# Moving a bucket sort from the edge stage into the hops of a graph kernel, with ten dense blocks in place of nine

**Trace summary.** One profiled execution on the slowest core, in us unless ns is written; L12 is line 12 of the kernel. 1 busy time (PEld: TensorE's weight loads), 2 busy tenths in 40 slices (PEclk: granted clock), 3 DMA queues, 4 the chain that ended last, 5 costly groups with the idle time before them and its releaser, 6 DMA issues.

```text
span 1283.8 us, 33819 instructions
## 1 busy us (share of the span) xinstructions
PE 947.8 (74%) x10024; PEld 758.3 (59%) x10025; DVE 1005.2 (78%) x4471; ACT 445.8 (35%) x1273; POOL 681.3 (53%) x717
## 2 busy tenths in 40 slices
PE   2666666698999995436877887788777878888750
PEld 1565665477888884224655666566666656666540
DVE  7988888766545563577989898989888898989857
ACT  1555555511000232001343443333343334334436
POOL 5000000293000445777777777777777777777741
PEclk9899999899999997555688878787787788778965
DMA  3000000000000122734555555556555655556511
GB/s 90 1 0 0 0 0 0 1 2 1 1 2 3 46 56 63 233 107 138 174 167 162 163 172 158 166 157 173 159 170 156 173 160 159 170 149 195 167 56 51
DMA packets 90276, 128.42 MB, mean 100 GB/s; under 512 B 32997, under 2 KB 52633, under 8 KB 90137
## 3 DMA queue, kind: packets, MB, share of 16 engines
q0 software_dynamic: 26112, 71.34, 19.3%
q1 hardware_dynamic: 64025, 55.35, 14.7%
HBM read 119.87 MB, written 6.75 MB: 99 GB/s over the span
## 4 chain that ended last, share of the span: by engine, by line
PE 36%; DVE 26%; POOL 19%; issue 14%; DMA 2%; DVEq 2%; ACT 2%; ACTq 0%; SPq 0%; POOLq 0%
POOL region L819 19%; PE bank L1625 14%; DVE stage L915 5%; PE bank L1563 4%; DVE PQ L1255 3%; DVE t L1188 3%; PE bank L1565 2%; PE bank L1714 2%; PE bank L1727 2%; PE bank L1667 2%; PE bank L1663 2%; PE bank L1754 1%; DVE aggT L915 1%; DMA region<-src_split,region 1%; PE bank L1705 1%
## 5 line engine op out<-in xcount | busy, mean ns | idle before, releaser
L819 POOL DMA_INDIRECT region<-src_split,region x544 | 559.9, 1029 | 167.4 <-issue 163.0
L1625 PE MATMUL bank<-U,region 128*128 128x256 f16 (+1 forms) x1875 | 227.4, 276 | 12.4 <-DVE U L1049 6.9
L1625 PEld LDWEIGHTS bank<-U,region 128*128 128x128 fp8e4 x1875 | 183.7, 99 | 44.9 <-DVE t L1084 6.0
L1188 DVE SCALAR_TENSOR_TENSOR t<-bank,vec 128x128 f32<-128x128 f32 x544 | 124.7, 284 | 76.2 <-PE bank L1667 75.7
L1705 PE MATMUL bank<-U,region 128*128 128x128 f16 x468 | 108.0, 253 | 101.1 <-DVE PQ L1255 100.8
L1894 ACT CAST region<-bank 128x500 f32 x202 | 119.7, 593 | 96.1 <-PE bank L1565 73.3
L1663 PE MATMUL bank<-region,ident 128*128 128x512 f16 x272 | 99.2, 452 | 69.5 <-DMA region<-src_split,region 54.4
L1563 PE MATMUL bank<-stage 128*128 128x175 f16 x544 | 92.3, 255 | 51.9 <-DVE stage L915 26.3
L1970 ACT CAST region<-bank 128x512 f16<-128x512 f32 x234 | 124.5, 583 | 13.6 <-PE bank L1714 12.6
L1959 ACT ACTIVATE ws<-zs,b2s 128x4 f32<-128x4 f32 x136 | 40.4, 297 | 239.3 <-DVE t L1188 238.9
L719 POOL MEMSET region<- 128x1875 uint8 x1 | 1.7, 1661 | 226.7 <-ACT region L1894 226.7
(11 more groups left out here) (274 smaller groups left out, 2105.0 us busy)
## 6 DMA issues: line engine op xcount, KB each, us to landing
region<-slot_rows SPq DMA_DIRECT2D x117, 256.0 KB
region<-src_split,region POOLq DMA_INDIRECT x544
region<-in_dst_dram SPq DMA_DIRECT2D x136, 64.0 KB
U<-src_split SPq DMA_DIRECT2D x2, 1600.0 KB, 12.8
region<-tgt_split SPq DMA_DIRECT2D x136, 16.0 KB
src_split<-y SPq DMA_DIRECT2D x25, 64.0 KB, 1.5
src_split<-pq SPq DMA_DIRECT2D x25, 64.0 KB, 1.7
tgt_split<-pq SPq DMA_DIRECT2D x25, 64.0 KB, 2.0
```

The lines of the kernel that those rows point to most:

```text
L819: nc.gpsimd.indirect_dma_start(out=G[:, p * TPS + i, :], out_offset=None, in_=src_split, in_offset=bass.IndirectOffsetOnAxis(ap=listed[n % ...
L1188: z = nc.vector.scalar_tensor_tensor(out=spare[i][:, :], in0=bank[q % 2][:, i * P:(i + 1) * P], scalar=0.0, in1=vec[:, W2, :], op0=ALU.max ...
L1625: z = nc.tensor.matmul(bank[2 * (k % 2) + p][:, 0:width], count[:, h, b * P:(b + 1) * P], U[k % 2][:, h, 0:width], start=h == 0, stop=h == ...
```

**Timings so far.**

| | before |
|---|---|
| time, median of 3 launches | 1288.0 us (1285.71 to 1289.16) |
| profiled launch | 1285.52 us, span 1283.8 us |
| granted TensorE clock, mean | 0.833 |
| TensorE busy | 947.8 us (74%) |
| VectorE busy | 1005.2 us (78%) |
| ScalarE busy | 445.8 us (35%) |
| GpSimd busy | 681.3 us (53%) |
| chain that ended last | PE 36%, DVE 26%, POOL 19%, issue 14% |

**Task.**

```python
x = -0.000202 + 1 * jax.random.normal(..., (3125, 128), jnp.float32)
src, dst = ...          # 50000 random edges, both directions, and a loop per node, sorted by dst
...
for _ in range(3):      # first layer
    msg = (x * norm_out[:, None])[src]
    agg = jax.ops.segment_sum(msg, dst, num_segments=N)
    x = 0.5 * (agg * norm_in[:, None]) + 0.5 * h0
x = _layernorm(h0 + x @ W.T)
...
edge_feat = jnp.concatenate([x[src], x[tgt]], axis=1)     # second layer
h = jax.nn.relu(edge_feat @ W1 + b1)
w = jax.nn.sigmoid(h @ W2 + b2)[:, 0]
agg = jax.ops.segment_sum(w[:, None] * x[src], tgt, num_segments=N)
out = _layernorm(x + agg) * gamma + beta
return _layernorm(x + out)
```

**Modification.** The whole sort moves ahead of the edge stage: half a block is taken up every third step of the 75 block steps of the hops. GpSimd now makes the keys and the loads, VectorE scans, numbers and places, TensorE counts with one product in place of twenty and fills and turns the slots, ScalarE copies. All slots lie in memory before the edge stage. The halves of P and y are written straight into the on-chip tables, from where they are stored for the gathers, and are no longer loaded back. One more block is dense: 31 sets of four batches remain (124 batches), and 130 units. The edge stage has 135 steps; a batch stands in each of the first 124, a unit in steps 3 to 132. Most of the test of the inputs moves out of the edge stage too, the key work moves from the first hop to the counting stage, the bucket starts are found ahead of the hops, and the hop loops are unrolled.

```diff
-    POOLED = 34
+    POOLED = 31
     BATCHES_POOLED = POOLED * BPS
-    FIRST_BLOCK = 16
+    FIRST_BLOCK = 15
     DENSE = NB - FIRST_BLOCK
...
-    LEAD = UNITS + 3
+    LEAD = 3
     TOTAL = UNITS * DENSE
+    STEPS = TOTAL + LEAD + 2
...
+    batch_at = [None] * STEPS
+    for b in range(BATCHES_POOLED):
+        batch_at[b] = b
+
+    def due(at, first, every, end):
+        n, left = divmod(at - first, every)
+        return n if left == 0 and 0 <= n < end else None
...
-        p_table = u0_words[:, 0:NB * D].bitcast(f16).rearrange("p (b k) -> p b k", k=2 * D)
+        p_table = xs_words[:, 0:NB * D].bitcast(f16).rearrange("p (b k) -> p b k", k=2 * D)
...
-            for j, table in enumerate((p_table, y_table)):
-                sp.dma_start(table[:, :, :], src_split[:, j * 2 * D:(j + 1) * 2 * D]
-                             .rearrange("(b p) k -> p b k", p=P)).then_inc(tables_loaded, 16)
...
+            sp.wait_ge(slots_stored, 16 * DENSE)
+            for s in range(STEPS):
+                b = batch_at[s]
...
+            def sort_keys(hs):                     # GpSimd
...
+                nc.gpsimd.tensor_copy(src_here[:, :], src_of[:, here])
+                nc.gpsimd.tensor_copy(dst_here[:, :], dst_of[:, here])
...
+                link(nc.gpsimd.tensor_tensor(key_hot[hs % 2][:, :, :], key_marks[:, :, :],
+                                             key_here[:, :].unsqueeze(1).broadcast_to([P, NB + 1, REACH]), ALU.subtract))
+                nc.gpsimd.tensor_scalar(key_hot[hs % 2][:, :, :], key_hot[hs % 2][:, :, :], 0.0, None, ALU.is_equal)\
+                  .then_inc(keyed, 1)
+
+            def sort_loads(hs):
+                g.wait_ge(keyed, hs + 1)
+                if hs >= 2:
+                    g.wait_ge(slots_psum, hs - 1)
+                for i, load in enumerate((src_here, dst_here)):
+                    z = nc.gpsimd.tensor_tensor(loads[hs % 2][:, i, :, :], key_hot[hs % 2][:, :, :],
+                                                load[:, :].unsqueeze(1).broadcast_to([P, NB + 1, REACH]), ALU.mult)
+                z.then_inc(loads_ready, 1)
...
+            def sort_vector(s):                    # VectorE, after block step s of the hops
+                judge_input(s)
+                hs = due(s, 3, 3, HALF_BLOCKS)
+                if hs is not None:
+                    sort_scan(hs)
+                hs = due(s, 5, 3, HALF_BLOCKS)
+                if hs is not None:
+                    sort_numbers(hs, s - 1)
+                hs = due(s, 7, 3, HALF_BLOCKS)
+                if hs is not None:
+                    sort_places(hs)
...
+            def count_earlier(hs, s):              # TensorE
+                pe.wait_ge(scanned, hs + 1)
+                if hs:
+                    pe.wait_ge(chain["sort"], 3 * (hs - 1) + 1)
+                nc.tensor.matmul(bank[6 if s < 2 * NB else 2][:, 0:NB + 1], earlier[:, :], running[:, :, REACH - 1],
+                                 start=True, stop=True).then_inc(off_psum, 1)
+
+            def fill_slots(hs, s):
+                pe.wait_ge(placed, hs + 1)
+                pe.wait_ge(loads_ready, hs + 1)
...
+                for t in range(REACH):
+                    z = nc.tensor.matmul(to, place_hot[:, t // 2, :, t % 2], loads[hs % 2][:, :, :, t], start=t == 0,
+                                         stop=t == REACH - 1)
+                z.then_inc(slots_psum, 1)
...
+            def sort_products(s):
+                i = due(s, 13, 6, DENSE)
+                if i is not None:
+                    turn_slots(i, s)
+                hs = due(s, 4, 3, HALF_BLOCKS)
+                if hs is not None:
+                    count_earlier(hs, s)
+                hs = due(s, 8, 3, HALF_BLOCKS)
+                if hs is not None:
+                    fill_slots(hs, s)
...
             for k in range(3):
-                if k == 2:
-                    pe.wait_ge(sort_set, 1)
-                    pe.wait_ge(inroot_ready, NB)
-                    for half in range(2):
-                        z = nc.tensor.matmul(bank[5][0:1, half:2 * NB:2], lower_upper[:, half:half + 1], indeg[:, :],
-                                             start=half == 0, stop=True, skip_group_check=True)
-                    z.then_inc(pos_psum, 1)
                 for b in range(NB):
                     hop(k, b, b % 2)
+                    sort_products(k * NB + b)
...
-            for b in range(BATCHES_POOLED):
-                n, q = divmod(b, BPS)
-                u = b - LEAD
...
-                scored(n, n % 2, q)
-                if b >= 2:
-                    sums((b - 2) // BPS, (b - 2) // BPS % 2, (b - 2) % BPS)
+            for s, b in enumerate(batch_at):
+                u = s - LEAD
+                if b is not None:
+                    scored(b // BPS, b // BPS % 2, b % BPS)
+                    if b >= 2:
+                        sums((b - 2) // BPS, (b - 2) // BPS % 2, (b - 2) % BPS)
                 if 0 <= u < TOTAL:
                     fetch_pair(u)
                 if 0 <= u - 2 < TOTAL:
                     sum_pair(u - 2)
```

More of the change, by code:

```diff
@@ L227, in gnn_kernel @@
         marks = carve(stage, taken, [2, P, 2], f16)
[L228 to L233, removed]
+        key_marks = carve(stage, taken, [NB + 1, REACH], f16)
+        restart = carve(stage, taken, [NB + 1, REACH], f16)
+        key_hot = [carve(stage, taken, [NB + 1, REACH], f16) for _ in range(2)]
+        running = carve(stage, taken, [NB + 1, REACH], f16)
+        slots = carve(stage, taken, [DENSE, UNITS * 8], f16)
         earlier = carve(stage, taken, [P], f16)
@@ L237, in gnn_kernel @@
         row_no = carve(stage, taken, [2])
[L238 to L250, removed]
+        units = carve(stage, taken, [4], f16)
+        key_here = carve(stage, taken, [REACH], f16)
+        src_here = carve(stage, taken, [REACH], f16)
+        dst_here = carve(stage, taken, [REACH], f16)
+        off_here = carve(stage, taken, [REACH], f16)
+        place_here = carve(stage, taken, [REACH], f16)
+        half_ids = carve(stage, taken, [HALF_BLOCKS])
+        landed = carve(stage, taken, [1])
+        landed_marks = carve(stage, taken, [DENSE * UNITS, 4], f16)
+        starts_f = carve(stage, taken, [HALF_BLOCKS])
+        starts = carve(stage, taken, [HALF_BLOCKS], i32)
         assert taken[0] <= (DEEP - 1) * stage_words
-        taken = [TB * P]
-        e_one = carve(aggT, taken, [T])
-        e_two = carve(aggT, taken, [T])
+        taken = [0]
+        loads = [carve(aggT, taken, [2, NB + 1, REACH], f16) for _ in range(2)]
+        place_hot = carve(aggT, taken, [REACH // 2, P, 2], f16)
+        turned_slots = [carve(aggT, taken, [P], f16) for _ in range(DENSE)]
         assert taken[0] <= NPAD
+        KEYS_FROM = NB - -(-2 * T // D)
+        taken = [0]
+        e_one = carve(ys_words, taken, [T])
+        assert taken[0] <= KEYS_FROM * D
+        taken = [KEYS_FROM * D]
+        key_of = carve(ys_words, taken, [T], f16)
+        half_of = carve(ys_words, taken, [T], f16)
+        dst_of = carve(ys_words, taken, [T], f16)
+        src_of = carve(ys_words, taken, [T], f16)
+        assert taken[0] <= NB * D
+        e_two = carve(hx_words, [0], [T])
         outsum = sb("outsum", [P, P], f32)
@@ L432, in gnn_kernel @@
             "prep", "hop0", "hop1", "hop2", "norm", "verdict", "last", "s_set", "s_edges", "s_nodes", "s_last",
-            "keys", "where", "sort")}
+            "keys", "sort")}
         block = ctx.enter_context(nc.Block())
+        JUDGED = 17
+        KEYS_DONE = 14 + JUDGED
         def chained(eng, name, before, length):
@@ L573, in _, with store_slots @@
               .then_inc(w_loaded, 16)
+            def store_slots(i):
+                sp.wait_ge(slots_copied, i + 1)
+                sp.dma_start(slot_rows[i].rearrange("m (a k) -> (m a) k", k=P), turned_slots[i][0:UNITS * 8, :])\
+                  .then_inc(slots_stored, 16)
             def tables(c, p):
-                if not (is_static(c) and c >= NB):
+                if c < NB:
                     sp.wait_ge(y_split, c + 1)
[L580 to L583, removed]
+                    sp.dma_start(src_split[c * P:(c + 1) * P, 2 * D:4 * D], y_table[:, c, :]).then_inc(y_tabled[p], 16)
+                if c < 2:
                     return
                 sp.wait_ge(pq_split, c - 1)
[L586 to L592, removed]
+                sp.dma_start(src_split[(c - 2) * P:(c - 1) * P, 0:2 * D], p_table[:, c - 2, :]).then_inc(p_tabled[p], 16)
+                sp.dma_start(tgt_split[(c - 2) * P:(c - 1) * P, :].rearrange("p (a k) -> p a k", a=2),
+                             q16[p][:, :, :]).then_inc(q_tabled[p], 16)
+            for s in range(2 * NB):
+                i = due(s, 14, 6, DENSE)
+                if i is not None:
+                    store_slots(i)
+            for c in range(NB + 2):
                 tables(c, c % 2)
+                i = due(2 * NB + c, 14, 6, DENSE)
+                if i is not None:
```

(132 more changed lines are left out.)

503 lines of the change are left out of this document (210 added, 293 removed).

**Predicted.** It took GpSimd's gathers to bound the edge stage and TensorE the hops: -64 (fewer gathers) + 30 (tail) + 33 (products) + 6 (waits) - 7 (work leaving the hops) = -2 us, hence 1284 us, between 1262 and 1311.

**Outcome.** The edit cost 1.8% of the run time.

The changed kernel takes 1309.76 us (median of 8 launches, 1308.65 to 1316.24), the kernel before 1288.35 us beside it. The ratio is 1.0177, with a 95% interval of 1.0157 to 1.0198: slower by 1.8%, near the upper end of the range that was given (1311 us), and on the other side of the forecast of 1284 us.

A forecast was written before the change was run, and what follows sets the result against it.

The forecast's parts named there:

- The key work: Hops: key work leaving the first hop and bucket starts no longer found between hops give back some 7 us.
- 33 products: Hops, on TensorE: 400 fill matmuls for twenty half blocks, about 0.083 us each at full clock, add 33 us.
- 6 waits: Hops: waits between the four engines that pass a half block on add 6 us.
- That TensorE bounds the hops: Three hops: TensorE is busy for all 15 of 15 us at a granted clock of 1.00.
- counts and turns: Hops, on TensorE: counting is one product instead of twenty and adds little; turning the slots has no term.
- The sort that leaves VectorE frees time nobody waits for: Edge stage: GpSimd issues gathers without a break, VectorE has room at 56.7 of 64 us, so removing the sort gains nothing.
- The batches and the tail: Edge stage: 136 batches become 124, 48 gathers fewer, saving 64 us; units after the last batch give 30 us back.
- The strongest way to the other side: Hops: the sort's chain misses three hop steps of pace, TensorE stalls a microsecond in some 25 steps; 1308 us, slower.

**Why the prediction was wrong.**

The main cause: the change gives GpSimd long operations to do beside stages that VectorE paces, and they slow VectorE. Together that costs some 44 to 47 us, more than twice the 21 us that the kernel lost. With GpSimd's key arithmetic and input test cut to 8 of 816 columns the changed kernel took 1279.95 us instead of 1309.76 us. With its long sort operations in the hops cut to 40 of 520 columns it took 1292.89 us. An estimate from the two, which were not run together: about 1265 us without either, well under the 1288 us of the kernel before. These runs leave the work out, so they price it; they are no way to do it.

- *The key work was booked as a gain only.* The prediction put down 7 us for key work leaving the first hop and bucket starts no longer found between hops. It didn't ask what the key work, and the input test that joins it, would do where they went. They went beside the counting, where VectorE is the busiest engine: 54.9 of 64 us with GpSimd idle, 63.1 with GpSimd at work. There VectorE's 1400 column operation took 1098 ns while GpSimd worked and 879 ns once it was done. The stages up to the first hop product grew by 31 us. This term was missing, and leaving the work out is enough to turn the sign.
- *The hops: 32 us forecast (33 products, 6 waits, less 7), 65 us measured.* That TensorE bounds the hops was true of the kernel before: it was idle for 10 of 245 us. In the changed one it is busy 46 us longer and idle 18 us longer. Two terms failed. The waits, put at 6 us, came to 24.5 us: 18.7 us for the scan ahead of the count, 5.8 us ahead of the fill. Most of that is the scan coming late, because an operation of VectorE's hop work takes up to 1.24 us instead of 0.29 us beside a long GpSimd one; with GpSimd's long operations cut, the two waits fell to 9.0 us. And the products were priced too low: the fill, put at 0.083 us each by scaling with the clock, took 41.4 us for 400, 0.104 us each also at full clock, and counts and turns, put at little or not at all, took 6.3 us. Nor was it TensorE's work alone that set the length of the changed hops. Leaving out 380 of 400 fill products made the kernel 20 us slower, at 1329.34 us: GpSimd's operations then fell beside VectorE's hop work more often (16 of 25 of that operation slowed, instead of 8), and the granted clock in the second hop fell from 1.00 to 0.91. With GpSimd's operations cut as well, the same products were worth 25 us (1292.89 to 1267.7 us).
- *The part of the hops that remains.* With both cuts the hops still take 265 us against 244 us before. These 21 us are not split further; VectorE's own sort operations stay in them, and TensorE still waits 14 us there for the scan.
- *"The sort that leaves VectorE frees time nobody waits for" was wrong, in the kernel's favour.* The gathers didn't run at a fixed pace. With the sort's long operations gone from VectorE, and most of the input test with them, they were issued every 1.279 us instead of every 1.334 us, 27 us over 495 gaps. With the sort moved but nine dense blocks and 136 batches kept, the same 544 gathers took 693.5 instead of 724.4 us. With the sort's VectorE operations alone put back into the edge stage the gathers took 20.8 us longer and the kernel 1328.08 us, 18 us more. The other 6 us or so were not tried; before the change five gathers stood beside the input test and one 128x3200 addition, and took 5.4 us more than their usual time. VectorE's share of a 64 us stretch hid it: 56.7 us busy looked like room, but an operation of VectorE can hold a gather up whether or not VectorE is full.
- *The batches and the tail were right in kind.* Between the changed kernel with 136 and with 124 batches, the stretch from first to last gather differs by 60 us, forecast at 64. The units after the last batch cost 21 us, put at 30. With nine dense blocks the moved sort took 1338.89 us, so the tenth block gave 29 us.

In the counting and in the hops it is the pair of engines, not the load of either. The Trainium skill, page "SBUF — State Buffer", section "Who interferes with whom", states that a VectorE instruction with two SBUF inputs contends with a GpSimd instruction that reads SBUF. The trace agrees for the two operations named above: both have two such inputs, and one of the lengthened operations in the hops, of 1.23 us, started 0.04 us behind a GpSimd operation and ended 0.14 us behind it. A cast of VectorE with one such input was slowed too, of which that sentence does not speak: in the second hop its median was 644 ns in the run with the fill products cut, and 227 ns with GpSimd's long operations cut.

The strongest way to the other side named the right stage: a sort chain that doesn't keep pace, with a stall of a microsecond in some 25 steps, at 1308 us. The stall came as it said, 24.5 us in 23 waits, but by another link: the prediction had the length of the chain in mind, and the scan waited for the keys that GpSimd makes for only 2.5 us. That its total is near the measured time is in part luck. It left out 31 us ahead of the hops and some 15 us of TensorE's products, and 36 us of gain in the edge stage on the other side.

**What to carry to other kernels.**

Work that moves to an idle engine is not free: ask which engine paces the stage it moves into, and whether the two slow each other; compare one instruction's mean duration with and without the other engine at work. When an experiment takes work away and the kernel gets no faster, that work stood in a wait for something else; look at what its going moved side by side, take the wait away first, and then price the work. When VectorE has room by its busy share, look at the spread of the durations beside it, since one long gather among many short ones shows a hold-up that the mean hides.

**What the hardware showed that was not expected.**

- Indirect gathers of GpSimd are held up by VectorE's long operations. The median was 946 ns. The longest beside the sort's operations was 2.26 us before, the longest of all 1.25 us without the sort there and 2.23 us with its operations put back; 3.89 us was reached beside one 128x3200 addition. The Trainium skill's page "SBUF — State Buffer", section "Who interferes with whom", says of a probe that `tensor_tensor` did not stall a DMA; here the operations put back, most of them of that kind, raised the mean gather from 975 to 1016 ns, and the measurement decides. Of the 27 gathers of 1.3 us or more in that run, 13 overlapped the 128x2560 comparison, a `tensor_tensor`, and 12 the scan; beside the sum, which has one input, gathers kept 0.94 or 0.95 us.
- The 52 column fill products, with weights and columns read at a stride, take about 0.1 us each at a granted clock of 1.00 (20 in 2.07 us), nearly as long as the hop products of 256 columns (25 in 2.92 us, 0.12 us). Why was not tried.
- With the fill products cut, TensorE's waits were often paid twice in the second hop. Of eight waits of 2.5 to 2.9 us five were followed by 25 products in 4.3 to 4.6 us, but three by 25 in 2.92 or 2.93 us, as at a granted clock of 1.00. The length of the one wait does not decide it, and what does was not tried.
